# A share of the gelu sums on VectorE with a semaphore of its own, and a pair's end placed among the next pair's logits

**Profile.** One profiled execution on the slowest core, in us unless ns is written; L12 is line 12 of the kernel. 1 busy time (PEld: TensorE's weight loads), 2 busy tenths in 40 slices (PEclk: granted clock), 3 DMA queues, 4 the chain that ended last, 5 costly groups with the idle time before them and its releaser, 6 DMA issues.

```text
span 3062.8 us, 62144 instructions
## 1 busy us (share of the span) xinstructions
PE 2946.4 (96%) x19748; PEld 2450.0 (80%) x19748; DVE 1932.1 (63%) x4533; ACT 1908.2 (62%) x4482; POOL 1441.7 (47%) x1351
## 2 busy tenths in 40 slices
PE   7996999999999999999999999999999999999998
PEld 7996888877778888777788887777888877778886
DVE  5665666666666666666666666666666666666655
ACT  4553665676666656766666667666666676666667
POOL 0001444555544445555444445554444455544457
PEclk9997999999999999999999999999999999999999
DMA  9993101111111011111111011111110111111000
GB/s 197 209 209 100 28 19 26 34 34 32 34 32 29 21 24 34 34 32 34 32 29 23 21 34 34 32 34 32 31 24 19 34 34 32 34 32 33 21 16 11
DMA packets 104383, 134.68 MB, mean 44 GB/s; under 512 B 10111, under 2 KB 98751, under 8 KB 99903
## 3 DMA queue, kind: packets, MB, share of 16 engines
q1 hardware_dynamic: 97442, 131.00, 18.9%
q10 hardware_dynamic: 6896, 3.09, 0.5%
HBM read 118.98 MB, written 15.07 MB: 44 GB/s over the span
## 4 chain that ended last, share of the span: by engine, by line
PE 51%; POOL 24%; issue 10%; DVE 8%; ACT 5%; DMA 1%; SPq 1%; POOLq 0%; DVEq 0%; ACTq 0%
POOL arena L965 23%; PE bank L518 6%; PE bank L519 6%; PE bank L486 5%; PE bank L549 5%; PE bank L373 5%; PE bank L473 4%; PE bank L474 4%; PE bank L500 3%; ACT arena L900 3%; PE bank L382 2%; DVE arena L695 2%; PE bank L386 2%; DVE arena L578 2%; DVE mx L705 2%
## 5 line engine op out<-in xcount | busy, mean ns | idle before, releaser
L965 POOL TENSOR_TENSOR arena<-arena 128x386 f32<-128x386 f32 x1024 | 1046.8, 1044 | 216.9 <-ACT arena L854 211.7
L853 ACT ACTIVATE arena<-bank,b_s 128x386 f32<-128x386 f32 x1024 | 595.3, 581 | 573.4 <-DVE arena L578 533.5
L373 PE MATMUL bank<-arena,w_s 128*128 128x386 f32 x2048 | 827.9, 491 | 12.6 <-POOL arena L965 11.4
L578 DVE TENSOR_TENSOR arena<-bank,ratio 128x386 f32<-128x386 f32 x1024 | 569.7, 558 | 347.5 <-PE bank L386 345.1
L854 ACT ACTIVATE arena<-arena,b_s 128x386 f32<-128x386 f32 x1024 | 624.4, 610 | 0.0
L382 PE MATMUL bank<-x_hi,w_hi 128*128 128x386 f32 x1024 | 569.2, 556 | 40.0 <-ACT arena L853 32.7
L978 POOL TENSOR_TENSOR gst<-gst,half 128x4 f32<-128x4 f32 x32 | 32.4, 1012 | 1006.9 <-DVE gst L687 1006.9
L373 PEld LDWEIGHTS bank<-arena,w_s 128*128 128x128 f32 x2048 | 372.9, 190 | 69.2 <-POOL arena L965 51.9
L473 PE MATMUL bank<-k_f,arena 128*128 128x193 f32 x1600 | 397.8, 331 | 15.6 <-ACT arena L900 10.1
L900 ACT ACTIVATE arena<-bank,mx 128x193 f32<-128x193 f32 x800 | 325.6, 426 | 120.5 <-DVE mx L705 120.1
L474 PE MATMUL bank<-rw,arena 128*128 128x193 f32 x1600 | 393.1, 328 | 0.0
(11 more groups left out here) (149 smaller groups left out, 4252.4 us busy)
## 6 DMA issues: line engine op xcount, KB each, us to landing
a_rep<-u_scratch SPq DMA_DIRECT2D x32, 1600.0 KB, 9.8
arena<-in_x SPq DMA_DIRECT2D x192, 196.0 KB
g_bc<-g_scratch SPq DMA_DIRECT2D x64, 193.0 KB, 3.5
hk<-in_txt SPq DMA_DIRECT2D x32, 128.0 KB, 2.2
u_scratch<-k_f SPq DMA_DIRECT2D x32, 100.0 KB, 2.2
u_scratch<-q_f SPq DMA_DIRECT2D x32, 100.0 KB, 2.2
out<-o_s SPq DMA_DIRECT2D x64, 48.5 KB
out<-o_s SPq DMA_DIRECT2D x64, 48.0 KB
```

Source lines behind the costliest of these rows:

```text
L373: mm(yb[:, 0:T2], w2_s[:, f, :], gelu1[:, f % RING, :], start=(f == 0), stop=(f == NF - 1)).then_inc(S["w2_done"], 1)
L578: v.tensor_tensor(gelu2[:, f % RING, :], zb[f % 2][:, 0:T2], ratio[:, :], ALU.mult).then_inc(S["z2_done"], 1)
L853: a(gelu1[:, f % RING, :], zb[f % 2][:, 0:T2], ACT.Gelu, bias=b1_s[:, f:f + 1]).then_inc(S["g_done"], 1)
L965: g.tensor_tensor(gelu1[:, f % RING, :], gelu1[:, f % RING, :], gelu2[:, f % RING, :], ALU.add).then_inc(S["hs_done"], 1)
```

**Old kernel.**

- median of 3: 3070.77 us (3063.59 to 3072.99)
- profiled execution: 3064.61 us, span 3062.8 us
- TensorE busy: 2946.4 us (96%)
- VectorE busy: 1932.1 us (63%)
- ScalarE busy: 1908.2 us (62%)
- GpSimd busy: 1441.7 us (47%)
- mean granted clock of TensorE: 0.993

**Computes.**

```python
B, L, C, E, dff = 64, 193, 128, 8, 512
h = concat([tokens(x), txt], axis=1)
qkv = group_norm(layernorm(h) @ W_qkv)            # q, k: 8 heads x 8; v: 8 heads x 16
logits = q.k + q.rpe_k + k.rpe_q                   # relative terms, by i - j
attn = softmax(logits)
out = attn @ v + attn . rpe_v
h = h + group_norm(out)
x = layernorm(h)
top_p, _ = top_k(softmax(x @ Wg), 2); top_p = top_p / sum(top_p)
ffn = 0
for i in range(2):
    g = gelu(einsum('btd,edf->ebtf', x * top_p[..., i:i+1], W1) + b1)
    ffn = ffn + einsum('ebtf,efd->btd', g, W2) + b2.sum(0)
h = h + ffn
```

**Patch.** SCHEDULE is laid out anew. A "~" marks a step that belongs to the turn after the one in which it used to stand: the last four products with W2 (~w2t), the output's sum, transposes and copies (~ot, ~otr, ~ocopy), the gates' rows and broadcast (~grow, ~bcast), the split input (~xin), the residual (~hres) and now four early MLP steps (~a) run between the logits and transposes of the next pair. Twelve of the MLP steps are "C": the sum of such a step is made by VectorE, two steps later, and counted by dve_sum; the other twenty are made by GpSimd and counted by pool_sum. The output's sum gets a buffer of its own, osum, and the gates' rows are transposed into bank zb[0].

```diff
 SCHEDULE = (
-    "qs0 qs1 am0 hkeep c c vt log0 am1 qs2 log1 am2 st1 log2 log3 log4 log5 log6 am3 log7 log8 log9 nb1 qs3 log10 log11 log12 txt tr0 c xt1 tr1 rel0 tr2 rel1 tr3 rel2 tr4 qs4 inv rel3 tr5 rel4 tr6 rel5 rel6 proj pv0 rec0 gmean pv1 rec1 gvar place0 place1 c omean gaff c ovar c c c c c nqk c c oaff onorm c oh2 c c mean2 c c var2 top c gate c c gate2 c c grow c c c c c c c w2t bcast xin nv w2t w2t w2t ot a a otr hres ocopy a"
+    "am0 vt qs0 ~grow ~w2t ~w2t qs1 log0 am1 log1 ~w2t log2 log3 ~w2t am2 qs2 qs3 log4 ~ot ~hres qs4 log5 ~bcast log6 am3 ~xin hkeep log7 log8 log9 log10 log11 log12 ~otr txt tr0 ~a tr1 st1 ~a rel0 ~a tr2 nb1 rel1 tr3 inv ~ocopy rel2 tr4 xt1 ~a rel3 tr5 rel4 tr6 c rel5 rel6 c proj pv0 gmean rec0 pv1 rec1 gvar place0 place1 C C omean C gaff C c ovar C c c c C C oaff onorm C oh2 c mean2 nqk c nv C var2 C top C c gate C c c c c c C gate2 c c"
 ).split()
-AHEAD = SCHEDULE.count("a")
+STEPS = [s for s in SCHEDULE if s in ("~a", "~A")] + [s for s in SCHEDULE if s in ("c", "C")]
+AHEAD = sum(s in ("~a", "~A") for s in STEPS)
+BY_DVE = [f for f, s in enumerate(STEPS) if s in ("~A", "C")]
+BY_POOL = [f for f, s in enumerate(STEPS) if s in ("~a", "c")]
...
+        def sum_wait(eng, f, n):
+
+            if f < 0 and is_first(n):
+                return
+            who, name = (BY_DVE, "dve_sum") if f % NF in BY_DVE else (BY_POOL, "pool_sum")
+            eng.wait_ge(S[name], n * len(who) + who.index(f % NF) + 1 - (len(who) if f < 0 else 0))
...
             embed_done(eng)
-            turn(attend, mlp, end, None, 0, 1, setup)
-            with eng.Fori(0, PAIRS - 2) as n:
-                turn(attend, mlp, end, n, n + 1, n + 2)
-            turn(attend, mlp, end, PAIRS - 2, PAIRS - 1, None)
-            turn(attend, mlp, end, PAIRS - 1, None, None)
+            turn(attend, mlp, end, None, None, 0, 1, setup)
+            turn(attend, mlp, end, None, 0, 1, 2)
+            with eng.Fori(0, PAIRS - 3) as k:
+                turn(attend, mlp, end, k, k + 1, k + 2, k + 3)
+            turn(attend, mlp, end, PAIRS - 3, PAIRS - 2, PAIRS - 1, None)
+            turn(attend, mlp, end, PAIRS - 2, PAIRS - 1, None, None)
+            turn(attend, mlp, end, PAIRS - 1, None, None, None)
...
             def mlp(f, n):
                 dve.wait_ge(S["z_ready"], n * NF + f + 1)
-                ring_wait(dve, S["hs_done"], f, n)
+                sum_wait(dve, f - RING, n)
                 v.tensor_tensor(gelu2[:, f % RING, :], zb[f % 2][:, 0:T2], ratio[:, :], ALU.mult).then_inc(S["z2_done"], 1)
+                if f - SUM_LAG in BY_DVE:
+                    k = (f - SUM_LAG) % RING
+                    dve.wait_ge(S["g_done"], n * (2 * NF) + 2 * (f - SUM_LAG) + 2)
+                    v.tensor_tensor(gelu1[:, k, :], gelu1[:, k, :], gelu2[:, k, :], ALU.add).then_inc(S["dve_sum"], 1)
...
                 elif s == "grow":
+                    if not is_first(t):
+                        pe.wait_ge(S["g_done"], t * (2 * NF) - 3)
                     pe.wait_ge(S["p1_ready"], t + 1)
-                    nc.tensor.transpose(pv[0][0:8, 0:GW], ep[0:GW, :], ident[0:GW, 0:GW]).then_inc(S["gates_t"], 1)
+                    nc.tensor.transpose(zb[0][0:8, 0:GW], ep[0:GW, :], ident[0:GW, 0:GW]).then_inc(S["gates_t"], 1)
...
-                if f >= SUM_LAG:
+                if f - SUM_LAG in BY_POOL:
                     gelu_sum(f - SUM_LAG, n)
```

More of the change, by code:

```diff
@@ L90 @@
 SCHEDULE = (
-    "qs0 qs1 am0 hkeep c c vt log0 am1 qs2 log1 am2 st1 log2 log3 log4 log5 log6 am3 log7 log8 log9 nb1 qs3 log10 log11 log12 txt tr0 c xt1 tr1 rel0 tr2 rel1 tr3 rel2 tr4 qs4 inv rel3 tr5 rel4 tr6 rel5 rel6 proj pv0 rec0 gmean pv1 rec1 gvar place0 place1 c omean gaff c ovar c c c c c nqk c c oaff onorm c oh2 c c mean2 c c var2 top c gate c c gate2 c c grow c c c c c c c w2t bcast xin nv w2t w2t w2t ot a a otr hres ocopy a"
+    "am0 vt qs0 ~grow ~w2t ~w2t qs1 log0 am1 log1 ~w2t log2 log3 ~w2t am2 qs2 qs3 log4 ~ot ~hres qs4 log5 ~bcast log6 am3 ~xin hkeep log7 log8 log9 log10 log11 log12 ~otr txt tr0 ~a tr1 st1 ~a rel0 ~a tr2 nb1 rel1 tr3 inv ~ocopy rel2 tr4 xt1 ~a rel3 tr5 rel4 tr6 c rel5 rel6 c proj pv0 gmean rec0 pv1 rec1 gvar place0 place1 C C omean C gaff C c ovar C c c c C C oaff onorm C oh2 c mean2 nqk c nv C var2 top C c gate C c c c c c C gate2 c c"
 ).split()
-AHEAD = SCHEDULE.count("a")
-assert SCHEDULE.count("c") + AHEAD == NF and SCHEDULE.count("w2t") == LAG and AHEAD <= LAG
+STEPS = [s for s in SCHEDULE if s in ("~a", "~A")] + [s for s in SCHEDULE if s in ("c", "C")]
+AHEAD = sum(s in ("~a", "~A") for s in STEPS)
+BY_DVE = [f for f, s in enumerate(STEPS) if s in ("~A", "C")]
+BY_POOL = [f for f, s in enumerate(STEPS) if s in ("~a", "c")]
+assert len(STEPS) == NF and SCHEDULE.count("~w2t") == LAG and AHEAD <= LAG
+assert all(f < NF - SUM_LAG for f in BY_DVE)
 FILLS = (OCT + 1) // 2
@@ L179, in fused_block @@
         gate_row = sb("gate_row", [8, GW])
+        osum = sb("osum", [P, T2])
         rs2 = sb("rs2", [P, 4])
@@ L215, in fused_block @@
             onorm h2_ready logits top_done dl_ready e_ready e1_ready gap_ready p1_part p1_ready gates_t gate_rows g_out p1_bc e_bc rstd_t rstd_rows r_out
-            xp_done ffn_in xh_done gtmp otmp rel_ready z_ready z2_done g_done hres_done h_kept hs_done w2_done ot_ready o_t os_ready out_done""".split()
+            xp_done ffn_in xh_done gtmp otmp rel_ready z_ready z2_done g_done hres_done h_kept pool_sum dve_sum w2_done ot_ready o_t os_ready out_done""".split()
         S = {n: sem(n) for n in names}
@@ L243, in embed_done, with turn @@
             eng.wait_ge(S["x_used"], 4 * NT0)
-        def turn(attend, mlp, end, n, late, early, setup=None):
+        def turn(attend, mlp, end, prev, n, late, early, setup=None):
             f, ahead, w = AHEAD, 0, NF - LAG
@@ L250, in turn @@
                     setup()
-                if s == "c":
+                if s in ("c", "C"):
                     if n is not None:
@@ L254, in turn @@
                     f += 1
-                elif s == "a":
-                    if late is not None:
-                        mlp(ahead, late)
+                elif s in ("~a", "~A"):
+                    if n is not None:
+                        mlp(ahead, n)
                     ahead += 1
-                elif s in OUTPUT:
+                elif s[1:] in OUTPUT:
+                    if prev is not None:
+                        end(s[1:], prev, w)
+                    w += s == "~w2t"
+                elif s[0] == "~":
                     if n is not None:
-                        end(s, n, w)
-                    w += s == "w2t"
+                        attend(s[1:], n)
                 elif s in EARLY:
@@ L333, in _ @@
                     tokens(0)
[L334 to L346, removed]
@@ L347, in _ @@
-            repeat_gates(0)
[L348 to L353, removed]
+            sp.wait_ge(S["xk_t"], 1)
+            tokens(1)
+            spread(0)
+            sp.dma_start(rv[:, :], arr["rel_v"]).then_inc(S["rv_in"], 16)
+            embed_done(sp)
+            for piece in range(2):
+                sp.dma_start(w1_st[piece].rearrange("d (e f) -> d e f", f=FF),
+                             w1[4 * piece:4 * piece + 4, :, :].rearrange("e d f -> d e f")).then_inc(S["w1_in"], 16)
@@ new lines, in _ @@
+            sp.dma_start(w2_s[:, :, :], arr["w2"]).then_inc(S["w2_in"], 16)
+            for k in range(2):
+                sp.wait_ge(tok_out[k], 16 * (NT0 // 2))
+            sp.wait_ge(S["xk_t"], 2)
+            tokens(2, lambda: sp.wait_ge(S["log_ready"], FILLS))
+            spread(1)
+            repeat_gates(0)
+            sp.wait_ge(S["xk_t"], 3)
+            tokens(3, lambda: sp.wait_ge(S["log_ready"], 2 * FILLS))
+            spread(2)
+            with sp.Fori(0, PAIRS - 4) as k:
+                repeat_gates(k + 1)
+                store(k)
+                sp.wait_ge(S["xk_t"], k + 4)
+                tokens(k + 4, lambda: sp.wait_ge(S["log_ready"], k * FILLS + 3 * FILLS))
+                spread(k + 3)
@@ L354, in _ @@
+            repeat_gates(PAIRS - 3)
+            store(PAIRS - 4)
             sp.wait_ge(S["log_ready"], (PAIRS - 1) * FILLS)
@@ L360, in _ @@
             store(PAIRS - 1)
-            sp.wait_ge(S["out_done"], 64 * PAIRS + 64)
+            sp.wait_ge(S["out_done"], PAIRS * 64 + 64)
         @block.tensor
@@ L371, in w2_step @@
                     pe.wait_ge(S["w2_in"], 16)
-                pe.wait_ge(S["hs_done"], n * NF + f + 1 + RING)
+                sum_wait(pe, f, n)
                 mm(yb[:, 0:T2], w2_s[:, f, :], gelu1[:, f % RING, :], start=(f == 0), stop=(f == NF - 1)).then_inc(S["w2_done"], 1)
@@ L395, in end @@
                     for k, (a, w) in enumerate(GT):
-                        i = nc.tensor.transpose(yb[0:w, k * P:(k + 1) * P], hres[:, a:a + w], ident)
+                        i = nc.tensor.transpose(yb[0:w, k * P:(k + 1) * P], osum[:, a:a + w], ident)
                     i.then_inc(S["o_t"], 1)
```

(11 more changed lines are left out.)

**Forecast.** The prediction took TensorE to bound the dense stretch (30.98 of 31.5 us busy), with gains left at the seam of two turns. It summed 3071 - 62 (seam and logits) + 7 (last gates' trip) = 3016 us, range 2975 to 3062.

**Outcome.** Run time went down by 2.3%.

The kernel after takes 2997.37 us (median of 4, 2996.04 to 2999.55) against 3067.18 us before in the same job: a ratio of 0.9772, 95% interval 0.9751 to 0.9793, so 70 us faster. The forecast was 3016 us, range 2975 to 3062.

A forecast was written before the change was run, and what follows sets the result against it.

The forecast's parts named there:

- TensorE is the bound, and the gelu sums only keep pace with it: Dense MLP stretch: TensorE busy 30.98 of 31.5 us, needs all 1.18 us between layers; GpSimd's sums merely keep pace.
- Giving VectorE twelve sums shortens little: Gelu sums: moving 12 of 32 from GpSimd to VectorE, about 0.6 us each, unloads GpSimd but shortens little.
- The gain lies at the seam: Seam of two turns, with the logits after it: 2 us won per turn, 31 x 2 = 62 us.
- The 2.6 us at the seam: From 1616.1 to 1622.8 us: chain of 6.7 us holding about 4 us of TensorE work; 2.6 us the most winnable.
- the logits, of which 1 us was counted as a gain: After the seam: first logits wait for VectorE's masks, 0.91 and 1.49 us; moving masks ahead wins at most 1 us.
- The exposed trip of the last gates: Last gates: one trip through memory with no other work beside it, costing some 7 us.
- The other side: Among the logits: VectorE, in order, waits for gates' broadcast, delaying maxima; 2.5 us lost per turn, 3093 us; slower chance 0.15.

**Why the prediction was right in its direction and close in its size.**

The forecast was 3016 us; the time is 2997.4 us, inside the range. It said 55 us faster, and it was 70. The main cause of the gain is the order of the steps: with the order alone, all sums left on GpSimd, the kernel took 2997.6 us. In the new order no MLP steps stand nearly back to back at the seam of two turns, and in the kernel after TensorE's gaps before MLP steps are 23.0 us where they were 103.7.

- **TensorE is the bound, and the gelu sums only keep pace with it.** Right. With the order changed alone the kernel took 2997.6 us; with the sums shared as well, 2997.4. With all sums left out of the old kernel it took 3084.8 us, not less than the 3065.3 of the kernel before in that job, though the chain of waits before gave GpSimd 24%. That share named the last to arrive of two engines with the same step of 1.2 us.
- **Giving VectorE twelve sums shortens little.** Right for the whole, but as a neutral step only in the new order. In the old order it cost 25 us (3090.3 against 3065.3), and the waits of MLP steps for their bank grew from 117.5 to 160.7 us.
- **The gain lies at the seam: 2 us a turn of 3.6 at the most (2.6 at the seam, 1 in the logits), 62 us.** The place is right, and the size somewhat larger: a turn shrank from 87.39 to 85.24 us, 2.15 us. TensorE's gaps before the first matmul of MLP steps fell from 103.7 to 23.0 us over the span; 1.65 us a turn of this is the third, fourth and fifth step, which stood nearly back to back at the seam. Putting four early steps back to back in the new order cost 77 us; putting only the output's steps back at the seam cost 143 us, of which some 60 us are TensorE's clock.
- **The 2.6 us at the seam, as 6.7 us of chain less 4 us of work.** The number is right in part by luck. In those 6.7 us TensorE ran two products with W2 and five MLP steps, not four and two, some 5 us of work, and its gaps in them were 1.65 us. Two more gaps, 0.31 and 0.63 us, stood just ahead, before the third and fourth of the last products with W2; together that is 2.59 us. In the kernel after 0.74 us of it is left, so this part gave 1.85 us.
- **The step that missed: the logits, of which 1 us was counted as a gain, as the first of them wait for VectorE's masks of 0.91 and 1.49 us.** In the kernel before they did not wait: they start at 1622.84 us, ahead of these masks (1624.69 and 1626.93 us), after a gap of 0.03 us a turn. What stood in the logits was one gap of 0.62 us before the seventh group, and it went. But the wait before the first of them grew from 0.03 to 1.17 us a turn, though the first mask had been placed ahead: VectorE makes it in 1.89 us, behind a sum of 1.67 us and beside two sums on GpSimd. In all the logits lost 0.5 us a turn. What made up for it stood nowhere in the forecast: 0.78 us before the 16th and 18th MLP steps and about 0.39 us before the transposes, which now have MLP steps among them. Against these stand 0.37 us before the product for the second layernorm's mean and 0.16 us before the gates' rows, which it did not have either. So part of the closeness of 62 us to what the turns gave is luck.
- **The exposed trip of the last gates, with no other work beside it, 7 us.** The length is near and the exposure wrong. From the transpose of the last gates' rows to the last pair's first MLP step it takes 6.5 us (2937.0 to 2943.5 us), but the last products with W2 and the output's transposes run beside it, and TensorE stands for 0.65 and 1.76 us. The last pair also loses its seam; from its first projections to the end the kernel takes 181.4 us where it took 180.5. That is 1 us instead of 7, and with the steady turns (29 x 2.15 = 62 us), some 2 us in the second turn and 5 us in the first stretch, up to the second pair's projections, it makes the 68 us between the two profiled spans.
- **The other side: the broadcast of the gates among the logits holds up VectorE.** It did not come about. The gates' two broadcasts land 3.6 us after issue by the profile, and VectorE waits for them in the last pair alone, 0.7 and 0.2 us. But the size of the risk in a misplaced step was underrated: moving two MLP steps out of the seam of the old kernel and nothing else made it 71 us slower (3136.4 us), as the first logits then waited 2.9 us a turn for the block-diagonal q that GpSimd makes behind a sum, and TensorE's clock fell at 14 of the seams, which is some 31 of the 71 us.

Left open: how much each moved step is worth by itself. The prices of 77 and 143 us, each taken from the kernel after, add up to far more than 70, so they are not shares of the gain; and the early start of masks and q was not tried alone.

**What to carry to other kernels.**

When the bounding engine is already 96% busy, look at its gaps step by step and ask what else it has to do there: a step that needs one of two banks back costs nothing with other work beside it and about 0.5 us without, in this kernel. A chain through several engines is to be cut up and laid among independent work, and the makers of the next stage's inputs moved ahead of it at the same time; half of such a move, here two MLP steps taken out of the seam alone, was 71 us slower than none. A large share of an engine in the chain of waits is no proof that it binds: leave its work out once and look at the time.

**What the runs showed of the hardware that was not expected.**

- **VectorE held up by GpSimd.** With the new order and all sums on GpSimd, a multiplication and an addition of two columns took VectorE 0.97 and 0.92 us on average beside those sums, and 0.16 us in the kernel after. In the old kernel without any sums an addition of four columns took 2.65 us (median) beside GpSimd's block-diagonal q, and 0.24 us in the kernel before. The subtraction just before the two, which reads one operand from a bank, took 0.15 us in the same turn. The Trainium skill, "SBUF — State Buffer", section "Who interferes with whom", says that a VectorE instruction with two SBUF inputs contends with a GpSimd instruction that reads SBUF, and that issue order decides which of the two blocks; the traces agree, with these numbers. So work taken off GpSimd also frees VectorE, and GpSimd work that starts earlier can delay it: without any sums the old kernel was 20 us slower.
- **A pause of TensorE that costs again afterwards.** With the output put back at the seam of the new order, TensorE stood for 0.7 us, had four small operations, and stood for 2.15 us; the granted clock, 1.00 in the 14 us up to there, was 0.79 in the next 8 us, a mixture of the levels of 2.4 and 1.2 GHz. The kernel after, which pauses 0.5 and 0.9 us at its seam, kept 1.00 there. The same pause need not cost the same each time: with two MLP steps taken out of the old seam, TensorE paused 2.8 to 3.1 us at every steady seam by the gaps, and the clock fell at 14 of them (to 0.62 and 0.81 over 9 us at two in a row) and stayed at 1.00 at the others; the turns took 91.3 and 90.1 us against 88.5. The Trainium skill, "TensorE: Matmul & The Clock Gate", section "What's actually happening", describes the lower level as the default that activity lifts; the traces agree in so far as the fall comes behind a pause.
- **A table load moves with the order.** In the run with the early steps packed, ScalarE's load of 1.28 us before the first gelu fell where both banks were full and stood in TensorE's gap of 1.45 us. The Trainium skill, "ScalarE: Activation LUTs", section "What ACT_TABLE_LOAD costs", gives about 1283 ns for the load, and this trace has 1283.
